# Stack loads issued from ScalarE's queue one per step, and GpSimd's scaling and scatters moved between the masks

## What was changed

The six q and k loads and the v load of a round are no longer issued by SP at the round's start, but by ScalarE, one after each of steps 4 to 10. For the first three rounds SP issues the k loads and ScalarE the q and v loads. The output weights, loaded by ScalarE ahead of round 0 before, are loaded at the start of round 4. GpSimd issues its groups of five scatters in even rounds alone (2, 4, 6, 8 in place of 1, 2, 3, 4), and scales a span after step 5 in place of step 3 of the odd rounds. `SETS` is 4, `TPC` 4, `PAIRS` 2.

```diff
--- before.py
+++ after.py
@@ -922,6 +922,7 @@
     NC = S // CH
     STACK = 3 * HD + 2
     HIGH_STEP = 8
+    FIRST_LOAD = 4
     SENT_PER_ROUND = 5
     LEAD = 36
     TURN_LAG = 2
@@ -1035,29 +1036,28 @@
             last = PAIRS * (span + 1) * NC
             return [(slot, (last - 1 - slot) // STAGES + 1) for slot in range(STAGES)]
 
+        def set_heads(n):
+
+            i, g = set_of(n)
+            first = g * HG + i % PAIRS * PAIR
+            return i, i // PAIRS, slice(first, first + PAIR)
+
+        def load_part(queue, n, part, number):
+
+            i, b, heads = set_heads(n)
+            stack, r, (hi0, hi1, lo) = ((q_st[i], 0, (0, 2, 1)), (k_st[i], 1, (0, 1, 2)))[part]
+            at, name = ((hi0, "qk_hi"), (lo, "qk_lo"), (hi1, "qk_hi"))[number]
+            queue.dma_start(as_f32(stack[at * HD:(at + 1) * HD, :, :]),
+                            stack_rows(name)[r, :, heads, b * S:(b + 1) * S]).then_inc(qk_in[i], 16)
+
+        def load_v(queue, n):
+
+            i, b, heads = set_heads(n)
+            queue.dma_start(v_st[i][:].rearrange("p a h d -> p a (h d)"),
+                            v_rows[:, b * TQ:(b + 1) * TQ, heads.start // PAIR, :]).then_inc(v_in[i], 16)
+
         @block.sync
         def _(sp):
-            def set_heads(n):
-
-                i, g = set_of(n)
-                first = g * HG + i % PAIRS * PAIR
-                return i, i // PAIRS, slice(first, first + PAIR)
-
-            def load_qk(n):
-
-                i, b, heads = set_heads(n)
-                toks = slice(b * S, (b + 1) * S)
-                for part, r, (hi0, hi1, lo) in ((q_st[i], 0, (0, 2, 1)), (k_st[i], 1, (0, 1, 2))):
-                    for at, name in ((hi0, "qk_hi"), (lo, "qk_lo"), (hi1, "qk_hi")):
-                        sp.dma_start(as_f32(part[at * HD:(at + 1) * HD, :, :]),
-                                     stack_rows(name)[r, :, heads, toks]).then_inc(qk_in[i], 16)
-
-            def load_v(n):
-
-                i, b, heads = set_heads(n)
-                sp.dma_start(v_st[i][:].rearrange("p a h d -> p a (h d)"),
-                             v_rows[:, b * TQ:(b + 1) * TQ, heads.start // PAIR, :]).then_inc(v_in[i], 16)
-
             def rows(n):
 
                 i, _ = set_of(n)
@@ -1100,19 +1100,11 @@
                     sp.dma_start(share_rows[h * HD:(h + 1) * HD, :],
                                  scratch["shares"][span, h, :].partition_broadcast(HD)).then_inc(share_rows_in, 16)
 
-            load_qk(0)
-            load_qk(1)
-            load_v(0)
-            load_v(1)
-            load_qk(2)
+            for n in range(SETS - 1):
+                for number in range(3):
+                    load_part(sp, n, 1, number)
             rows(0)
-            load_v(2)
             for n in range(ROUNDS):
-                if n + SETS - 1 < ROUNDS:
-                    if n:
-                        sp.wait_ge(pv_done, n * NS)
-                    load_qk(n + SETS - 1)
-                    load_v(n + SETS - 1)
                 if n:
                     sort_out(n - 1, NC - 1)
                 if n % PAIRS == 1 and n > PAIRS:
@@ -1177,7 +1169,7 @@
 
                         pool.wait_ge(exp_done, (k + 1) * PAIR)
                         scatter(next(sent))
-                    elif k == TPC:
+                    elif k == TPC and n % PAIRS == 0:
                         for number in itertools.islice(sent, SENT_PER_ROUND):
                             scatter(number)
                     if n and k in diagonals:
@@ -1186,7 +1178,7 @@
                         p = probs[:, k % PR, :, 0:P]
                         nc.gpsimd.affine_select(out=p, in_=p, compare_op=ALU.is_ge, fill=0.0, base=0,
                                                 pattern=[[0, PAIR], [1, P]], channel_multiplier=-1).then_inc(masked, 1)
-                    if k == TPC - 1 and n % PAIRS == 1 and n > PAIRS:
+                    if k == TPC + 1 and n % PAIRS == 1 and n > PAIRS:
                         scale_span(n // PAIRS - 1)
             assert next(sent, None) is None
             scale_span(SPANS - 1)
@@ -1209,9 +1201,23 @@
                     act.wait_ge(stage_out[slot], 16 * OUTS * uses)
                 nc.scalar.copy(stage[slot][:], o_acc[c][:]).then_inc(staged, 1)
 
+            def load_piece(n, piece):
+
+                if piece < 6:
+                    load_part(act, n, piece % 2, piece // 2)
+                else:
+                    load_v(act, n)
+
+            for n in range(SETS - 1):
+                for number in range(3):
+                    load_part(act, n, 0, number)
+                if n:
+                    load_v(act, n - 1)
+            load_v(act, SETS - 2)
             row_high(0)
-            act.dma_start(keep["w_proj"][:], w_proj.rearrange("(g p) d -> p g d", p=P)).then_inc(w_proj_in, 16)
             for n in range(ROUNDS):
+                if n == SETS:
+                    act.dma_start(keep["w_proj"][:], w_proj.rearrange("(g p) d -> p g d", p=P)).then_inc(w_proj_in, 16)
                 for k, (c, j) in enumerate(steps):
                     w = min(CH, (c + 1) * CH - j * P)
                     step = n * NS + k
@@ -1223,6 +1229,10 @@
                         nc.scalar.activation(probs[:, k % PR, h, 0:w], scores_t[e % RING][:, 0:w], ACT.Exp).then_inc(exp_done, 1)
                     if k == HIGH_STEP and n + 1 < ROUNDS:
                         row_high(n + 1)
+                    if FIRST_LOAD <= k < FIRST_LOAD + 7 and n + SETS - 1 < ROUNDS:
+                        if k == FIRST_LOAD and n:
+                            act.wait_ge(pv_done, n * NS)
+                        load_piece(n + SETS - 1, k - FIRST_LOAD)
                     if k == 2 * BATCH - 1 and n:
                         stage_bank(n - 1, NC - 1)
                     if k == TPC + 2 * BATCH - 1:
```

## What the kernel has to compute

```python
q = _apply_rope(q, cos, sin)
k = _apply_rope(k, cos, sin)
scores = jnp.einsum('bhtd,bhsd->bhts', q, k)
scores = jnp.where(causal[None, None], scores, jnp.float32(-jnp.inf))
attn = jax.nn.softmax(scores, axis=-1) * E ** (-0.5)
o = jnp.einsum('bhts,bhsd->bhtd', attn, v)
o = o.transpose(0, 2, 1, 3).reshape(B, T, E)
return o @ w_proj + b_proj
```

## The kernel as it stood

| | |
|---|---|
| time, median of 3 | 994.86 us (991.62 to 996.32) |
| the profiled execution's own time | 991.92 us |
| span of the profile | 990.3 us |
| TensorE matmul busy | 874.6 us (88%) |
| VectorE busy | 362.2 us (37%) |
| ScalarE busy | 289.4 us (29%) |
| GpSimd busy | 281.1 us (28%) |

### Profiler output for the unedited kernel

The page is one execution under the profiler, slowest core; times in us unless marked ns, Lnnn a source line. Parts: engine busy times, 40 slices in busy tenths (PEclk is TensorE's granted clock), DMA queues, the critical chain, the costliest instruction groups (busy, mean ns, idle before and its releaser), DMA issues. The chain is left out here.

```text
span 990.3 us, 12502 instructions
## 1 busy us (share of the span) xinstructions
PE 874.6 (88%) x3533; PEld 525.3 (53%) x3534; DVE 362.2 (37%) x1086; ACT 289.4 (29%) x612; POOL 281.1 (28%) x360
## 2 busy tenths in 40 slices
PE   3989999479996899899899929989999999999990
PEld 2768777345553555455455314456666666666650
DVE  5852442575663556565566001111111111111110
ACT  2231130105553455454455600012222222222210
POOL 5733300215424321212212214403322222222331
PEclk9989999758997899999899959999999999999995
DMA  9396696896664566554541139993333333333326
GB/s 326 128 311 200 230 284 206 249 233 198 189 166 118 147 137 130 120 121 93 113 93 40 40 84 382 350 315 65 68 67 68 71 65 64 64 64 64 64 32 191
DMA packets 90775, 147.31 MB, mean 149 GB/s; under 512 B 29552, under 2 KB 38256, under 8 KB 90672
## 3 DMA queue, kind: packets, MB, share of 16 engines
q1 hardware_dynamic: 66224, 97.94, 36.0%
q0 software_dynamic: 9424, 18.69, 10.7%
q10 hardware_dynamic: 15088, 30.22, 9.1%
HBM read 81.21 MB, written 61.15 MB: 144 GB/s over the span
## 5 line engine op out<-in xcount | busy, mean ns | idle before, releaser
L1223 ACT ACTIVATE probs<-scores_t 128x512 f32<-128x512 f32 (+3 forms) x384 | 163.9, 491 | 174.7 <-PE scores_t L1335 158.7
L855 PE MATMUL gu<-w,rows_t 128*128 x624 | 197.4, 459 | 1.6 <-ACT rows_t L784 1.6
L1355 PE MATMUL o_acc<-probs,v_ones 128*64 128x512 f32 (+3 forms) x768 | 152.7, 521 | 17.7 <-POOL probs L1187 17.7
L1312 PE MATMUL maxima<-k_stack,q_stack 96*128 96x512 f32 (+3 forms) x384 | 143.5, 394 | 14.0 <-DMA k_stack<-qk_hi 8.9
L855 PEld LDWEIGHTS gu<-w,rows_t 128*128 128x128 f32 x624 | 115.1, 190 | 70.3 <-issue 20.6
L1335 PE MATMUL scores_t<-q_stack,k_stack 98*128 98x512 f32 (+3 forms) x384 | 140.7, 392 | 8.4 <-DMA q_stack<-row_lo 6.3
L1244 DVE CUSTOM_DVE_ANT_0 masked_scores<-maxima,mask_m 128x128 f32<-128x128 f32 (+3 forms) x256 | 121.5, 485 | 28.0 <-PE maxima L1312 22.7
L1248 DVE TENSOR_REDUCE mx<-maxima 128x1 f32<-128x512 f32 x128 | 88.2, 689 | 111.7 <-PE maxima L1312 107.6
L1335 PEld LDWEIGHTS scores_t<-q_stack,k_stack 98*128 98x128 f32 x384 | 74.7, 197 | 73.2 <-issue 47.6
L873 PE MATMUL down<-w,hidden_t 128*128 (+1 forms) x234 | 107.0, 593 | 0.8 <-DVE hidden_t L829 0.8
L1312 PEld LDWEIGHTS maxima<-k_stack,q_stack 96*128 96x128 f32 x384 | 78.6, 207 | 34.9 <-DVE mx L1248 10.4
(11 more groups left out here) (147 smaller groups left out, 858.2 us busy)
## 6 DMA issues: line engine op xcount, KB each, us to landing
w<-in_w_t ACTq DMA_DIRECT2D x8, 1408.0 KB, 7.3
routed<-blank_row ACTq DMA_DIRECT2D x20, 514.0 KB, 6.1
rows<-routed SPq DMA_DIRECT2D x39, 256.0 KB, 4.2
qk_hi<-st_hi SPq DMA_DIRECT2D x32, 256.0 KB, 4.2
qk_lo<-st_lo SPq DMA_DIRECT2D x32, 256.0 KB, 5.1
q_stack<-qk_hi SPq DMA_DIRECT2D x32, 256.0 KB, 5.3
k_stack<-qk_hi SPq DMA_DIRECT2D x32, 256.0 KB, 7.2
v_all<-o_t SPq DMA_DIRECT2D x16, 384.0 KB, 2.3
```

Source lines behind the costliest of these rows:

```text
L855: last = nc.tensor.matmul(gu[r][j][:, 0:I], rows_t[r][:, k * P:(k + 1) * P], w1[:, bass.ds(e, 1), k, j * I:(j + 1) * I].rearrange("p o n - ...
L1223: nc.scalar.activation(probs[:, k % PR, h, 0:w], scores_t[e % RING][:, 0:w], ACT.Exp).then_inc(exp_done, 1)
L1312: nc.tensor.matmul(mb[at % RING][:, 0:w], q_st[i][0:3 * HD, h, t * P:(t + 1) * P], k_st[i][0:3 * HD, h, c * CH:c * CH + w], start=True, st ...
L1355: last = nc.tensor.matmul(o_acc[c][2 * HD * h:2 * HD * (h + 1), CH - w:CH], v_st[i][:, j, h:h + 2, :].rearrange("p o d -> p (o d)"), probs ...
```

## Timing with the edit

Faster: a run takes 3.0% less time than it did.

The changed kernel takes 963.22 us (median of 4, 961.99 to 965.80), the kernel before 993.24 us on the same chip. The ratio is 0.9698 (95% interval 0.9663 to 0.9734): 30 us, or 3.0%, faster. The profiled executions have spans of 964.0 and 990.3 us.

What follows compares the result with a forecast made beforehand. TensorE was taken to set the pace in the attention stage. Gains of 16, 4 and 9 us make 29 us; less 4 and 1 us, net 24 us, giving 971 us as likeliest, range 960 to 984 us.

Steps and rivals of the forecast that it cites:

- The cause: Attention, odd rounds: shares issued behind seven stack loads land late, delaying GpSimd's scaling and masks; TensorE pauses 17.7 us for masks.
- The scaling two steps later: GpSimd's list, odd rounds: scaling put two steps later, leaving four steps for the shares to land; no size of its own.
- Pauses for masks: TensorE in attention, waiting for GpSimd's masked probabilities: about 16 of 17.7 us expected back.
- Low clock: TensorE slowed by a lower granted clock behind pauses: some 9 us expected back, an estimate from two stretches.
- Waits for the row maxima: TensorE in attention, waiting for row maxima copied into the query stack: 4 of 6.3 us expected back.
- strongest counter case: Row maxima copies share DMA engines with loads of steps 8 to 10: 3 us in 13 rounds, 39 us, about 1010 us.
- ScalarE's issues: 91 load issues on ScalarE in 13 rounds, 0.43 us each, 39 us; 4 us expected to reach TensorE.
- 1 us for the first loads: Start of attention: the first loads were expected to delay the first row maxima by 1 us.
- The 24 us of the forecast: Whole kernel: net gain expected, 29 us back less 4 us for issues on ScalarE and 1 us for the first loads.

## Afterwards

### Why the prediction was right, and where its sum was off

**The cause was named rightly.** In the kernel before, SP issued 1.9 MB of stack loads at the start of each round and the small copies of the shares behind them. In the odd rounds 3 to 11 GpSimd waited for the shares, 9 to 11 us from their issue, with the masks of steps 8 to 11 behind the scaling in its list, and TensorE waited for the masks. The shares of round 13, with no load ahead of them, were used 4.3 us after their issue. The main cause of the 30 us is that the shares now come in time, and one edit shows it: with nothing but the seven loads moved from the front to the back of SP's list the kernel took 965.4 us, 0.9697 of the time before, as against 0.9698 for the whole change. With the loads left in front but cut to few bytes it took 964.0 us, and the shares of round 3 were used 4.4 us after their issue: the loads' traffic made them slow to land.

**Two things make the shares timely, and the prediction named one.** Take as a mark the copy of the row maxima's high half that ScalarE makes behind step 8 of each round. In all 15 pauses for masks in the traces in which the masks followed the scaling at once, the pause was 1.3 us less than the time from the mark to the scaling. In the odd rounds 3 to 11 of the kernel before the shares were issued on average 6.1 us ahead of the mark and used 9.7 us after their issue, and the scaling started 1.5 to 5.3 us behind the mark. After the change these averages are 7.3 and 7.7 us, and the scaling starts from 0.7 us ahead of the mark to 2.4 us behind it. The shares are issued sooner where SP does not spend 3.2 us on issuing the loads right ahead of them: with these issues kept and few bytes in them it was 5.8 us ahead of the mark. They land faster because the loads are not sent just before them. As an estimate from these times and the 1.3 us, and without round 3's scatters, the pauses of the five rounds are 11.4 us before, 5.6 us with the sooner issue alone, 4.2 us with the faster landing alone and 1.1 us with both. The shares do not become as quick as without loads (7.7 us for 4.3): four of the seven loads are now issued in the 4 us behind them and travel beside them.

**The scaling two steps later gave nothing, and no steps were won by it.** The prediction counted it among the parts of the change that bring the pauses back, with four steps left for the shares to land. But in odd rounds without scatters GpSimd's list has nothing between the two places, and the masks of step 8 are due when they were due before.

**Pauses for masks: 16 of 17.7 us expected, 16.6 us came back** (17.7 to 1.1 us).

**Low clock: some 9 us expected, 10.6 us came back** (12.0 to 1.4 us). Behind a pause the granted clock was at its lower level, 0.50 or 1.2 GHz, and TensorE worked at half speed. The Trainium skill ("TensorE: Matmul & The Clock Gate", Part 1: The HAM clock gate) says that idleness throttles the array's clock to half and activity releases it; this trace agrees, with 0.50 in the 4 us behind the pause of 8.3 us, which ended at 312.5 us, and 1.00 again in 320 to 324 us, after TensorE had worked on.

**Waits for the row maxima: 4 of 6.3 us expected, 0.4 us came back.** This step failed. They went from 5 waits with the longest 3.0 us to 7 waits with the longest 1.2 us, 5.9 us in all. Of the 6.3 us, 1.6 were the wait for the very first row maxima, which fell to 0.3 with the new order of the first loads and the output weights out of their way; within the rounds the waits rose from 4.7 to 5.6 us. The long one, ahead of round 5, went, but the copies of the row maxima, issued after step 8, now travel beside loads of steps 8 to 10. Where the loads went behind these copies, at the back of SP's list, the waits within the rounds fell to 0 in the kernel before and to 1.9 us in the changed kernel; with the loads cut to few bytes they fell to 0. The danger that the prediction gave as its strongest counter case is real in kind, but at 0.3 to 1.2 us in six rounds, not 3 us in thirteen.

**ScalarE's issues: 4 us expected to reach TensorE, and 1 us for the first loads; neither is in the trace.** TensorE's wait for exponentials is 2.1 us before and after. The first row maxima were not delayed: the wait for them fell from 1.6 to 0.3 us, and the mark of step 8 in round 0 came at 237.30 for 238.22 us; a wait of 1.2 us for row maxima ahead of round 1 took that back, and in round 3 the mark stands at 300.20 and 300.10 us. One issue per step fits into ScalarE's idle time. Seven together do not: with all of them after step 2 the wait for exponentials rose to 10.8 us, the shares were used 8.2 to 9.3 us after their issue, and the kernel took 996.1 us, no faster than before. How much of this loss is the exponentials and how much the late shares was not measured apart. The 24 us of the forecast were too few mainly by these 5 us that were subtracted and never paid.

**What the other parts are worth.** GpSimd's reordering, which is the scatters' move alone, took 995.0 us by itself, ratio 1.0015 (0.9976 to 1.0054): nothing as long as the shares are late. On top of the moved loads it is worth 971.8 - 963.2 = 8.6 us by the medians, chiefly one pause of 4.5 us and the low clock behind it, in round 3, where five scatters stood between scaling and mask; the intervals of the two ratios, 0.9681 to 0.9826 and 0.9663 to 0.9734, overlap, so its size is loosely known. With the loads at the back of SP's list the kernel without it took 965.4 us and the one with it, which also has the new first loads and the late output weights, 960.0 us: 5.4 us. Moving the loads to ScalarE's queue is not needed: issued by SP behind its other work they gave 960.0 us, ratio 0.9664 (0.9590 to 0.9738). The Trainium skill ("DMA: Bandwidth & Descriptors", Issuing engines are not separate DMA queues) says that transfers of all issuing engines run on the same 16 DMA engines and interleave; the burst from ScalarE agrees, as it held up SP's shares about as long as SP's own loads did. The place of the output weights' load was not tried by itself; up to round 3 the marks show no gain from moving it out of the start.

### What to carry to other kernels

When a small transfer is on the path of an engine that must not wait, look at which bytes were issued in the 5 to 8 us ahead of it, on any queue, and move the bulk that has slack behind it: here loads needed more than a round later stood in front of copies needed within 7 us. It need not go all the way behind: bulk issued 7 to 4 us ahead in place of 5 to 2.6, with the copies themselves 1.6 us sooner, was enough here. Find the time at which the copies are due, here 1.3 us behind a mark, and count both the wait to be issued and the flight against it. Moving bulk to another engine's queue helps by its place in time, not by the queue, and that engine must have the gaps to issue it: one load per step did not hold up the exponentials, though it travelled beside the row maxima, and with seven in a row the whole gain was gone. A step moved in an engine's list past nothing is no change: look what stands between the two places. Count a pause of TensorE together with the low clock behind it, here 17 us of pauses and 11 us of clock.

### What the runs showed that was not expected

A gain at one pause need not last while its cause stays. With nothing changed but the scatters taken out of round 3, the pause for masks there fell from 8.3 to 3.4 us, and by the mark of step 8 in round 5 the kernel was 7.6 us ahead (349.46 for 357.07 us). At round 9 it was 7.7 us behind (447.84 for 440.16), and its time was that of the kernel before, 995.0 for 993.2 us. Each of the two traces has one odd round among five that is all but spared its pause, and it is one that follows a slow stretch. In the kernel before it is round 5, with 0.3 us, after 26.7 us from mark to mark at a granted clock of 0.81: its shares were issued 7.7 us ahead of the mark, and the scaling started 1.5 us behind it. With the scatters moved it is round 9, after 26.4 us at 0.81, with 8.0 and 1.2 us. In the other rounds the shares were issued 5.2 to 5.7 us ahead of the mark. That a slow stretch buys the next shares their time is what these numbers suggest; it was not tried by itself, and these are single executions of kernels whose times spread over 12 to 15 us.

Even where a pause gets shorter, the low clock behind it can fall on more work. In 308 to 320 us the kernel with the scatters moved worked through at a clock of 0.50 and lost 6 us; the kernel before stood idle for 4 us of that stretch, and the low clock cost it 0.50 x 3.53 + 0.23 x 4.00 = 2.7 us. From the mark of round 3 to that of round 4 the pause shorter by 4.9 us gave 1.5 us.

ScalarE needs about 0.48 us from one load to the next when it issues seven in a row (296.07 to 298.46 us for five of the gaps), as against 0.32 to 0.39 us for an issue that stands alone between two exponentials.
